# One word for eight experts, the state read behind the scores, the fill in pieces, a new order

## The chip, the cores and the metric

The kernel runs on one core of a Trainium2 chip. The metric is device time in microseconds (us), the median of several runs.

## The reference, cut to what matters

```python
x = x + retention(x); x = layernorm(x); x = layernorm(x + ffn(x)), with x of 8 x 1024 x 256, f32

def retention(x, wq, wk, wv, wg, wo):            # 8 heads, keys of 32, values of 64
    q, k, v, g = x @ wq, x @ wk * 32 ** -0.5, x @ wv, x @ wg
    qr, kr = rotate(q), rotate(k)                # by position: q * cos + every_two(q) * sin
    qk = einsum('bhik,bhjk->bhij', qr, kr) * mask    # causal, decaying per head
    qk = qk / clip(abs(qk.sum(-1, keepdims=True)), 1.0, None)
    out = einsum('bhij,bhjd->bihd', qk, v)
    out = out * rsqrt(mean(out * out, -1, keepdims=True) + 1e-5)
    return (silu(g) * out) @ wo

def ffn(x):                                      # 8 routed experts, 2 shared, hidden 128
    logits = x @ router_w + router_b
    gates = softmax(logits with all but the two largest at -inf)
    expert = lambda x, w1, w3, w2: (silu(x @ w1) * (x @ w3)) @ w2
    return sum over e of gates[e] * expert_e(x) + both shared experts of x
```

## The kernel before

The 8192 rows are worked on in 64 tiles of 128. Retention goes chunk by chunk (8 tiles a sequence): the scores within a tile come from one product, what lies before the tile from a running state of 32 x 65 per head, which the output product adds in. Matrix products are split into a high and a low part, three matmuls each. Eight tiles make a block: its rows are routed, scattered to one of two row buffers in HBM (sorted by expert, in 23 tiles of one expert each, taken in pairs), loaded back, put through their expert, stored, gathered by row, weighted and normalised. The row buffers are filled with harmless rows once at the start, so that slots that nobody uses hold numbers. Every engine's instruction order is fixed when the kernel is built: a list scheduler in `orders()` takes each part's assumed duration (`WEIGHT`), its predecessors and a due time (`DUE`) and lays out the queues and the four shared PSUM banks; each engine then runs its queue strictly in that order.

Of the kernel before, what the change touches and what calls it, by code (L numbers as in the profile page):

```python
# [11 lines left out]
HEADS, KD, HD = 8, 32, 64  # L12
# [11 lines left out]
HE = HD + 1  # L24
# [13 lines left out]
class Block:  # L38
    def __init__(self, r):
# [9 lines left out]
PAIRS = sum(b.pairs for b in BLOCK)  # L49
MAXTILES = max(b.tiles for b in BLOCK) + 1  # L50
ROWS = max(b.pairs for b in BLOCK) * 2 * P
BLOCK_OF_TILE = [b for b in BLOCK for _ in range(b.nt)]
BLOCK_OF_PAIR = [b for b in BLOCK for _ in range(b.pairs)]


X1_RING, BASE_RING, GATHERS, LISTS = 12, 20, 3, 3

CONST_WIDTHS = [("key_scale", HEADS), ("cos", CHUNKS * KD), ("sin", CHUNKS * KD), ("causal", P),
                ("per_chunk", HG), ("per_chunk_inv", HG), ("rowsum", CHUNKS * HEADS), ("ident", P),
                ("before", P), ("ones", P), ("full_tiles", MAXNT), ("below", EXPERTS * EXPERTS),  # L60
                ("tile_index", MAXTILES)]
CONST_AT, _at = {}, 0
for _name, _width in CONST_WIDTHS:
# [6 lines left out]
WEIGHT = {  # L70
# [10 lines left out]

DUE = {"XS": -1.5, "QK": -1.3, "V": 0, "G": -0.4, "ROT": -0.9, "QKT": -3.3, "SCORES": -0.2, "OUT": 0, "STATE": 0, "NORM": 0.4, "YT": -0.2, "WO": 0.3, "X1": 1, "X1T": 0.1,
       "LOGITS": 0.6, "ROUTE1": 0.4, "ROUTE2": -0.8, "ROUTE3": 0.9, "SCAT": 1.9, "SH": 3, "SW": 3, "RT": 3.4, "RH": 2.9, "RU": 3.2, "RW": 3.4, "GATH": 2.4, "COMB": 4.4, "FIN": 3.8}
LANDING, SIGNAL, PATIENCE, PAIR_PACE = 2.6, 0.1, 0.25, 0.95

# [8 lines left out]
def all_steps():  # L94
# [13 lines left out]
    step("sync", "ROUTER", 0, -1.6)  # L108
    step("sync", "FILL", 0, 0.5)
    for h in range(NT // 2):  # L110
        step("sync", "XL", h, 2 * h - 9, ("gpsimd", "XS", 2 * h - 3))
        step("sync", "RL", h, 2 * h - 2.5, ("vector", "WO", 2 * h - 3))
    for t in range(NT):
        c = t % CHUNKS
        at = lambda part: t + DUE[part]
        state = t - 1 if c else -1
# [17 lines left out]
        step("scalar", "G", t, at("G"), ("tensor", "G", t), ("vector", "OUT", t - 1))  # L134
        step("tensor", "SCORES", t, at("SCORES"), ("scalar", "QKT", t), ("vector", "OUT", t - 1))
        step("vector", "SCORES", t, at("SCORES"), ("tensor", "SCORES", t))
        step("tensor", "OUT", t, at("OUT"), ("vector", "SCORES", t), ("scalar", "V", t), ("vector", "STATE", state))
        step("scalar", "OUT", t, at("OUT"), ("tensor", "OUT", t), ("vector", "OUT", t - 1))
        step("vector", "OUT", t, at("OUT"), ("scalar", "OUT", t), ("scalar", "G", t), ("tensor", "YT", t - 1))
        step("gpsimd", "OUT", t, at("OUT"), ("vector", "OUT", t), ("vector", "NORM", t - 1))  # L140
        if updated >= 0:
            step("tensor", "STATE", t, at("STATE"), ("vector", "ROT", t), ("scalar", "V", t), ("tensor", "OUT", t - 1))
            step("vector", "STATE", t, at("STATE"), ("tensor", "STATE", t), ("tensor", "OUT", t if c else t - 1))
        step("vector", "NORM", t, at("NORM"), ("gpsimd", "OUT", t))
# [13 lines left out]
        step("vector", "LOGITS", t, at("LOGITS"), ("tensor", "LOGITS", t), ("vector", "WEIGH", b.r - 1))  # L158
        step("gpsimd", "SCAT", t, b.end + DUE["SCAT"] + 0.25 * (t - b.at), ("vector", "ROUTE2", b.r), ("sync", "FILL", 0, 8.0),
             ("sync", "LD", BLOCK[b.r - 2].pair0 + BLOCK[b.r - 2].pairs - 1 if b.r >= 2 else -1, LANDING))  # L160
    for b in BLOCK:
        at = lambda part: b.end + DUE[part]
        old = BLOCK[b.r - LISTS] if b.r >= LISTS else None
# [29 lines left out]
    for j in range(NT // 2):  # L193
# [16 lines left out]
        step("vector", "FIN", j, due + DUE["FIN"], ("gpsimd", "COMB", j))  # L210
        step("sync", "FIN", j, due + DUE["FIN"], ("vector", "FIN", j))
    return steps


# [104 lines left out]
def retention_moe_kernel(nc, x, xT, w_att, w_wo, w_ffn, w_router, b_router, consts, out):  # L319
# [6 lines left out]
    with ExitStack() as ctx:  # L326
# [67 lines left out]
        slots = sb("slots", [P, LISTS, MAXNT, 2], i32)  # L394
        gates = sb("gates", [P, LISTS, MAXNT, 2])
        passed, expert_of = sb("passed", [1, MAXTILES, EXPERTS]), sb("expert_of", [1, MAXTILES])
        tile_expert = sb("tile_expert", [1, LISTS, MAXTILES], i32)

# [105 lines left out]
        def _(sp):  # L504
# [35 lines left out]
            for part, t in schedule_of("sync"):  # L540
                if part == "WL":
                    load_weight(t)
                elif part == "CONST":
                    sp.dma_start(cst[:, :], consts).then_inc(s_cst, 16)
                elif part == "ROUTER":
                    sp.dma_start(wr[:, :, :], w_router).then_inc(s_router, 16)
                    sp.dma_start(br[:, :], b_router).then_inc(s_router, 16)
                elif part == "FILL":

                    for i in range(2):  # L550
                        sp.dma_start(xg[i], x[0:ROWS, :]).then_inc(s_fill, 16)
                elif part == "XL":
                    load_xT(t)
                elif part == "RL":
                    load_x(t)
                elif part == "LD":
                    load_rows(t)
                elif part == "RW":
                    store_rows(t)
                elif part == "FIN":  # L560
                    sp.wait_ge(result_sb, 2 * (t + 1))
                    sp.dma_start(out_v[t], base[:, ring(2 * t, BASE_RING), :]).then_inc(s_out[t % (BASE_RING // 2)], 16)
# [4 lines left out]
        def _(pe):  # L567
# [28 lines left out]
            for part, t in schedule_of("tensor"):  # L596
# [24 lines left out]
                elif part == "SCORES":  # L621
                    pe.wait_ge(qkT_sb, 3 * (t + 1))
                    if t:
                        pe.wait_ge(gated_sb, t)
                    for h in range(HEADS):
                        r, m = h % 4, h // 4
                        last = pe.matmul(S[:, r, m * P:(m + 1) * P], qkT[r * KD:(r + 1) * KD, t % 2, HG + m, :],  # L627
                                         qkT[r * KD:(r + 1) * KD, t % 2, m, :], start=True, stop=True,
                                         tile_position=(r * KD, 0))
                    last.then_inc(scores_ps, 1)  # L630
                elif part == "OUT":
                    pe.wait_ge(v_sb, HEADS * (t + 1))
                    pe.wait_ge(scores_sb, 2 * t + 1)
                    for r in (2, 3, 0, 1):
                        if r == 0:
                            pe.wait_ge(scores_sb, 2 * t + 2)
                        for m in range(HG):
                            last = pe.matmul(S[:, r, OUT][:, m * HE:(m + 1) * HE], scores[:, r, m, :], v[:, t % 2, 4 * m + r, :],  # L638
                                             start=(m == 0), stop=(c == 0), skip_group_check=True)
                    if c:  # L640
                        pe.wait_ge(state_sb, HG * updates(t - 1))
                        for m in range(HG):
                            for r in range(4):
                                rows = slice(r * KD, (r + 1) * KD)
                                last = pe.matmul(S[:, r, OUT][:, m * HE:(m + 1) * HE], qkT[rows, t % 2, m, :], state[rows, m, :],
                                                 start=False, stop=True, tile_position=(r * KD, 0), skip_group_check=True)
                    last.then_inc(out_ps, 1)
# [58 lines left out]
                elif part == "RT":  # L706
# [7 lines left out]
                    if t == b.pair0:  # L714
                        pe.wait_ge(experts_sb, b.r + 1)
                        if b.r == 0:
                            pe.wait_ge(w_low, len(parts))
                    i = 2 * (t - b.pair0)
                    experts[t] = [pe.value_load(tile_expert[0:1, b.r % LISTS, i + j:i + j + 1], min_val=0, max_val=EXPERTS - 1)
                                  for j in range(width(t))]  # L720
                elif part == "RH":
                    pe.wait_ge(rx_low, t + 1)
                    for j, e in enumerate(experts[t]):
                        pairs = [(a[:, t % 2, KC * j + k, :], w13_of(w, e, k)) for k in range(KC)
# [8 lines left out]
                elif part == "RW":  # L733
                    pe.wait_ge(rhT_low, t + 1)
                    for j, e in enumerate(experts.pop(t)):
                        pairs = [(rhT_h[:, j, :], w2_of(wf_h, e)), (rhT_l[:, j, :], w2_of(wf_h, e)),
# [115 lines left out]
        def _(pool):  # L852
            def scatter(t):
                b = BLOCK_OF_TILE[t]
                if t == b.at:
                    pool.wait_ge(slots_sb, b.r + 1)
                    if b.r == 0:
                        pool.wait_ge(s_fill, 32)
                    if b.r >= 2:
# [69 lines left out]
        def _(dve):  # L929
# [47 lines left out]
            def place(b):  # L977
                nt, at, n = b.nt, scanned(b), b.tiles
                rows = slice(SCANPAD, SCANPAD + nt)
# [28 lines left out]
                if b.r >= LISTS:  # L1008
# [5 lines left out]
                dve.tensor_tensor(slots[:, b.r % LISTS, 0:nt, 0], slot_sum[:, 0:nt], slot_b[:, 0:nt], ALU.subtract).then_inc(slots_sb, 1)  # L1014
                dve.tensor_scalar(tile_expert[:, b.r % LISTS, 0:n], expert_of[:, 0:n], float(EXPERTS - 1), None, ALU.min)\
                    .then_inc(experts_sb, 1)

# [38 lines left out]
            def state_update(t, c):  # L1056
                dve.wait_ge(state_ps, updates(t))
                new = bank("STATE", t)[:, 0:HG * HE].rearrange("p (m e) -> p m e", m=HG)
                if c == 0:
                    if t:  # L1060
                        dve.wait_ge(out_ps, t)
                    dve.tensor_copy(state[:, :, :], new).then_inc(state_sb, HG)
                else:
                    dve.wait_ge(out_ps, t + 1)
                    dve.wait_ge(state_sb, HG * updates(t - 1))
# [143 lines left out]
def shape_constants():  # L1209
# [28 lines left out]
    t["below"] = every(np.arange(EXPERTS)[None, :] < np.arange(EXPERTS)[:, None])  # L1238
    t["tile_index"] = every(np.arange(MAXTILES))
    return np.concatenate([t[name].reshape(P, width) for name, width in CONST_WIDTHS], 1).astype(f)  # L1240

# [37 lines left out]
```

## Time and profile before

| what | before |
|---|---|
| median of 3 runs | 1317.26 us (1317.03 to 1318.83) |
| the profiled execution's own time | 1317.41 us |
| its span in the profile | 1315.8 us |
| TensorE matmul (PE) busy | 1156.7 us (88%) |
| TensorE weight load (PEld) busy | 1025.1 us (78%) |
| VectorE (DVE) busy | 900.7 us (68%) |
| ScalarE (ACT) busy | 608.7 us (46%) |
| GpSimd (POOL) busy | 605.9 us (46%) |
| first matmul at | 13.68 us |
| no matmul in the last stretch | 1283 to 1316 us |

Busy times are those of one profiled execution and overlap between engines; a row of the timeline has its start, its length, the engine, the line, what it writes and reads, and in brackets the idle time before it with what ended it.

### The profile page before, as it was taken

The numbers are of one execution on the slowest core, as the hardware profiler recorded it, in microseconds if no ns is written. First come the engines' busy times: TensorE is split into PE (matmuls) and PEld (weight loads), VectorE is DVE, ScalarE is ACT, GpSimd is POOL, SyncE is SP. The second block draws the span as 40 slices with busy tenths as digits, with TensorE's granted clock in tenths as the row PEclk, the third lists the DMA queues.
The fourth block names the chain that finished last, engine by engine and source line by source line (L and its number), as shares of the span: only waits on it lengthen the run. The fifth ranks groups of instructions, "written<-read, shape, count | busy, mean of one in ns | idle before, by whom it ended". The sixth has DMA issues, their size and how long they took to land. (4 is left out here: it accounts for less than half of the span.)

```text
span 1315.8 us, 29964 instructions
## 1 busy us (share of the span) xinstructions
PE 1156.7 (88%) x10048; PEld 1025.1 (78%) x10048; DVE 900.7 (68%) x2406; ACT 608.7 (46%) x1752; POOL 605.9 (46%) x620
## 2 busy tenths in 40 slices
PE   2799989998999989999899989999899998998570
PEld 2688878887888878888788878888788877888460
DVE  1776866666687757877588666877578775886364
ACT  1745445444355444544445544554445444454240
POOL 1333382227543356436454265433564364533625
PEclk9799999999999989999899998999899998999795
DMA  9300021213232223322233132322233222322553
GB/s 330 113 25 26 18 96 49 73 58 107 71 110 85 84 82 101 106 65 78 86 98 111 57 116 62 108 87 81 85 101 105 66 77 85 89 90 84 173 163 100
DMA packets 87199, 121.84 MB, mean 93 GB/s; under 512 B 9264, under 2 KB 72752, under 8 KB 86960
## 3 DMA queue, kind: packets, MB, share of 16 engines
q1 hardware_dynamic: 74768, 86.37, 20.7%
q0 software_dynamic: 12288, 33.57, 8.2%
q8 instruction: 89, 1.46, 0.5%
q14 instruction: 54, 0.44, 0.1%
HBM read 70.62 MB, written 55.57 MB: 96 GB/s over the span
## 5 line engine op out<-in xcount | busy, mean ns | idle before, releaser
L876 POOL DMA_INDIRECT back<-yg,slots x128 | 128.2, 1002 | 80.8 <-issue 54.4
L908 POOL TENSOR_TENSOR rms<-meansq,minus_half 128x8 f32<-128x8 f32 x64 | 107.1, 1674 | 118.5 <-DVE meansq L1053 118.1
L586 PE MATMUL R<-watt_h,x_h 128*128 128x512 f32 x384 | 138.8, 444 | 22.5 <-POOL x_l L893 14.1
L864 POOL DMA_INDIRECT xg<-x,slots x128 | 128.7, 1006 | 53.3 <-issue 32.9
L902 POOL TENSOR_TENSOR qk_w<-qk_raw,cst 128x512 f32<-128x512 f32 x64 | 84.6, 1321 | 129.8 <-ACT qk_raw L762 124.9
L771 ACT ACTIVATE v<-R,cst 128x64 f32<-128x64 f32 x512 | 112.7, 344 | 66.6 <-PE R L586 66.6
L638 PE MATMUL S<-v,scores 128*128 128x65 f32 x1024 | 125.4, 276 | 3.6 <-issue 1.8
L638 PEld LDWEIGHTS S<-v,scores 128*128 128x128 f32 x1024 | 121.3, 194 | 7.4 <-issue 4.8
L586 PE MATMUL R<-watt_l,x_h 128*128 128x512 f32 x384 | 124.1, 405 | 0.0
L893 POOL TENSOR_TENSOR x_l<-xraw,x_h 128x256 fp32r<-128x256 f32 x64 | 49.7, 776 | 161.5 <-ACT x_h L750 161.3
L586 PE MATMUL R<-watt_h,x_l 128*128 128x512 f32 x384 | 123.3, 403 | 0.0
L586 PE MATMUL R<-wf_h,rx_h 128*128 x344 | 104.8, 305 | 2.1 <-DVE rx_l L1169 1.1
L586 PE MATMUL R<-wf_l,rx_h 128*128 x344 | 98.4, 286 | 0.0
L586 PE MATMUL R<-wf_h,rx_l 128*128 x344 | 98.4, 286 | 0.0
L586 PEld LDWEIGHTS R<-watt_h,x_h 128*128 128x128 f32 x384 | 63.3, 199 | 37.3 <-issue 14.2
L586 PEld LDWEIGHTS R<-watt_l,x_h 128*128 128x128 f32 x384 | 75.6, 197 | 18.5
L586 PEld LDWEIGHTS R<-watt_h,x_l 128*128 128x128 f32 x384 | 74.1, 193 | 18.0
L1094 DVE TENSOR_TENSOR scores<-S,cst 128x512 f32<-128x512 f32 x128 | 81.8, 680 | 6.6 <-PE S L627 6.6
L848 ACT ACTIVATE ry<-R 128x512 f32<-128x512 f32 x83 | 48.9, 590 | 67.5 <-PE R L586 66.4
L841 ACT ACTIVATE rhT_h<-R 128x256 fp32r<-128x256 f32 x88 | 33.4, 379 | 97.1 <-PE R L731 96.7
L919 POOL TENSOR_TENSOR hid_l<-hid,hid_h 128x256 fp32r<-128x256 f32 x64 | 47.6, 745 | 63.9 <-ACT hid_h L821 63.6
L1169 DVE TENSOR_TENSOR rx_l<-R,rx_h 128x512 fp32r<-128x512 f32 x87 | 57.9, 667 | 23.6 <-ACT rx_h L827 22.5
(181 smaller groups left out, 3198.6 us busy)
## 6 DMA issues: line engine op xcount, KB each, us to landing
xr<-xg SPq DMA_DIRECT2D x88, 256.0 KB, 3.0
yg<-ry SPq DMA_DIRECT2D x88, 256.0 KB, 2.2
xraw<-xT SPq DMA_DIRECT2D x32, 256.0 KB, 2.6
xres<-x SPq DMA_DIRECT2D x32, 256.0 KB, 3.0
out<-base SPq DMA_DIRECT2D x32, 256.0 KB, 2.8
base<-w_ffn SPq DMA_DIRECT2D x10, 384.0 KB, 3.6
xg<-x,slots POOLq DMA_INDIRECT x128
back<-yg,slots POOLq DMA_INDIRECT x128
```

Source lines behind the costliest of these rows:

```text
L586: last = pe.matmul(o, lhsT, rhs, start=(k == 0), stop=(k == len(pairs) - 1))
L638: last = pe.matmul(S[:, r, OUT][:, m * HE:(m + 1) * HE], scores[:, r, m, :], v[:, t % 2, 4 * m + r, :], start=(m == 0), stop=(c == 0), ski ...
L771: act.activation(v[:, t % 2, h, 0:HD], bank("V", t)[:, h * HD:(h + 1) * HD], ACT.Copy, scale=key_scale[:, h:h + 1]).then_inc(v_sb, 1)
L848: act.activation(ry[:, t % 2, 0:n, :], bank("RW", t)[:, 0:n * D].rearrange("p (j n) -> p j n", n=D), ACT.Copy)\
L864: pool.indirect_dma_start(xg[b.r % 2], bass.IndirectOffsetOnAxis(ap=slots[:, b.r % LISTS, t - b.at, i:i + 1], axis=0), x1[:, t % X1_RING, ...
L876: pool.indirect_dma_start(back[:, t % GATHERS, i, :], None, yg[b.r % 2][0:b.tiles * P, :], bass.IndirectOffsetOnAxis(ap=slots[:, b.r % LIS ...
L893: pool.tensor_tensor(x_l[:, t % 2, :, :], xraw[:, t // 2 % 2, :, t % 2 * P:(t % 2 + 1) * P], x_h[:, t % 2, :, :].bitcast(f32), ALU.subtrac ...
L902: pool.tensor_tensor(heads(qk_w[:, :]), heads(qk_raw[:, :]), sin[:, c:c + 1, :].to_broadcast([P, 2 * HEADS, KD]), ALU.mult).then_inc(qk_si ...
L908: pool.tensor_tensor(rms[:, :], meansq[:, :], minus_half[:, :], ALU.pow).then_inc(rms_sb, 1)
L919: pool.tensor_tensor(hid_l[:, e, :], hid[:, e, :], hid_h[:, e, :].bitcast(f32), ALU.subtract).then_inc(hid_low, 1)
L1094: dve.tensor_tensor(scores[:, 2 * m:2 * m + 2, :, :].rearrange("p b m n -> p (b m) n"), S[:, 2 * m:2 * m + 2, 0:2 * P].rearrange("p b (m n ...
L1169: dve.tensor_tensor(rx_l[:, t % 2, 0:n, :], bank("RT", t)[:, 0:n * P].rearrange("p (k n) -> p k n", n=P), rx_h[:, t % 2, 0:n, :].bitcast(f ...
```

## The change

Four things change together. (1) The expert numbers of a block's tiles are packed on VectorE into words of eight (three bits each); TensorE's queue loads one word for eight tiles and shifts and masks its registers, where it loaded one number per tile. (2) The matmuls of the queries with the running state are issued in the scores' part, start the accumulation there, and the weighted values add to it; the state may be updated as soon as the scores' part is done, and the scores' part waits for the state of the tile before. (3) The fill of the two row buffers, two transfers before, is eight transfers of 768 rows, each ordered 3.5 us (as assumed) behind the one before and behind the sixth weight part. (4) The assumed durations, due times and pace are new, parts of one kind keep their order, and the due times of the last block's tiles run ahead by a factor `RUSH`.

```diff
@@ -47,18 +47,22 @@
 PAIRS = sum(b.pairs for b in BLOCK)
-MAXTILES = max(b.tiles for b in BLOCK) + 1
+DIGITS = 8
+WORDS = -(-max(b.tiles for b in BLOCK) // DIGITS)
+MAXTILES = WORDS * DIGITS
 ROWS = max(b.pairs for b in BLOCK) * 2 * P
...
+FILLS = 8
+FILL_ROWS = 2 * ROWS // FILLS
 X1_RING, BASE_RING, GATHERS, LISTS = 12, 20, 3, 3
...
                 ("before", P), ("ones", P), ("full_tiles", MAXNT), ("below", EXPERTS * EXPERTS),
-                ("tile_index", MAXTILES)]
+                ("tile_index", MAXTILES), ("digit", MAXTILES)]
 CONST_AT, _at = {}, 0
@@ -68,8 +72,8 @@
 WEIGHT = {
-    "tensor": {"QK": 1.4, "V": 1.4, "G": 1.4, "QKT": 0.44, "SCORES": 0.77, "OUT": 2.3, "STATE": 0.6, "YT": 0.44, "WO": 1.43,
-               "X1T": 0.22, "LOGITS": 0.45, "ROUTE1": 0.45, "SH": 1.43, "SW": 1.43, "RT": 0.7, "RH": 1.45, "RU": 0.25, "RW": 0.75},
+    "tensor": {"QK": 1.4, "V": 1.4, "G": 1.4, "QKT": 0.44, "SCORES": 1.45, "OUT": 1.8, "STATE": 0.8, "YT": 0.44, "WO": 1.43,
+               "X1T": 0.22, "LOGITS": 0.45, "ROUTE1": 0.45, "SH": 1.43, "SW": 1.43, "RT": 0.45, "RH": 1.45, "RU": 0.25, "RW": 0.75},
     "scalar": {"XS": 0.41, "WEIGHT": 0.85, "QK": 0.8, "V": 2.0, "G": 0.6, "QKT": 1.0, "OUT": 0.6, "YT": 0.6, "X1T": 0.8,
@@ -79,9 +83,9 @@
-DUE = {"XS": -1.5, "QK": -1.3, "V": 0, "G": -0.4, "ROT": -0.9, "QKT": -3.3, "SCORES": -0.2, "OUT": 0, "STATE": 0, "NORM": 0.4, "YT": -0.2, "WO": 0.3, "X1": 1, "X1T": 0.1,
-       "LOGITS": 0.6, "ROUTE1": 0.4, "ROUTE2": -0.8, "ROUTE3": 0.9, "SCAT": 1.9, "SH": 3, "SW": 3, "RT": 3.4, "RH": 2.9, "RU": 3.2, "RW": 3.4, "GATH": 2.4, "COMB": 4.4, "FIN": 3.8}
-LANDING, SIGNAL, PATIENCE, PAIR_PACE = 2.6, 0.1, 0.25, 0.95
+DUE = {"XS": -1.8, "QK": -2.1, "V": -0.1, "G": 0, "ROT": -0.4, "QKT": -4.1, "SCORES": -1.1, "OUT": 0.7, "STATE": 0.4, "NORM": 0.5, "YT": 0.5, "WO": -0.1, "X1": -0.8, "X1T": -1.7,
+       "LOGITS": -1.1, "ROUTE1": 0, "ROUTE2": -1.2, "ROUTE3": 2.6, "SCAT": 0.1, "SH": 3, "SW": 4.1, "RT": 2.1, "RH": 2.5, "RU": 3.7, "RW": 4.4, "GATH": 2.9, "COMB": 6.3, "FIN": 4.5}
+LANDING, SIGNAL, PATIENCE, PAIR_PACE, RUSH = 2.6, 0.1, 0.1, 0.8, 0.65
@@ -106,13 +110,14 @@
     step("sync", "ROUTER", 0, -1.6)
-    step("sync", "FILL", 0, 0.5)
+    for i in range(FILLS):
+        step("sync", "FILL", i, 1.5 + 6.0 * i / FILLS, ("sync", "FILL", i - 1, 3.5), ("vector", "WEIGHT", FIRST_PARTS + 1))
     for h in range(NT // 2):
...
         c = t % CHUNKS
-        at = lambda part: t + DUE[part]
+        at = lambda part: t - RUSH * max(0, t - NT + BLOCK[-1].nt) + DUE[part]
         state = t - 1 if c else -1
@@ -132,15 +137,15 @@
         step("scalar", "G", t, at("G"), ("tensor", "G", t), ("vector", "OUT", t - 1))
-        step("tensor", "SCORES", t, at("SCORES"), ("scalar", "QKT", t), ("vector", "OUT", t - 1))
+        step("tensor", "SCORES", t, at("SCORES"), ("scalar", "QKT", t), ("vector", "OUT", t - 1), ("vector", "STATE", state))
         step("vector", "SCORES", t, at("SCORES"), ("tensor", "SCORES", t))
-        step("tensor", "OUT", t, at("OUT"), ("vector", "SCORES", t), ("scalar", "V", t), ("vector", "STATE", state))
+        step("tensor", "OUT", t, at("OUT"), ("vector", "SCORES", t), ("scalar", "V", t))
         step("scalar", "OUT", t, at("OUT"), ("tensor", "OUT", t), ("vector", "OUT", t - 1))
...
             step("tensor", "STATE", t, at("STATE"), ("vector", "ROT", t), ("scalar", "V", t), ("tensor", "OUT", t - 1))
-            step("vector", "STATE", t, at("STATE"), ("tensor", "STATE", t), ("tensor", "OUT", t if c else t - 1))
+            step("vector", "STATE", t, at("STATE"), ("tensor", "STATE", t), ("tensor", "SCORES", t if c else t - 1))
         step("vector", "NORM", t, at("NORM"), ("gpsimd", "OUT", t))
@@ -156,10 +161,10 @@
         step("vector", "LOGITS", t, at("LOGITS"), ("tensor", "LOGITS", t), ("vector", "WEIGH", b.r - 1))
-        step("gpsimd", "SCAT", t, b.end + DUE["SCAT"] + 0.25 * (t - b.at), ("vector", "ROUTE2", b.r), ("sync", "FILL", 0, 8.0),
+        step("gpsimd", "SCAT", t, ended(b) + DUE["SCAT"] + 0.25 * (t - b.at), ("vector", "ROUTE2", b.r), ("sync", "FILL", FILLS - 1, 6.0),
              ("sync", "LD", BLOCK[b.r - 2].pair0 + BLOCK[b.r - 2].pairs - 1 if b.r >= 2 else -1, LANDING))
     for b in BLOCK:
-        at = lambda part: b.end + DUE[part]
+        at = lambda part: ended(b) + DUE[part]
         old = BLOCK[b.r - LISTS] if b.r >= LISTS else None
@@ -209,7 +214,17 @@
         step("sync", "FIN", j, due + DUE["FIN"], ("vector", "FIN", j))
+    last = {}
+    for key in sorted(steps, key=lambda k: k[2]):
+        if key[:2] in last:
+            steps[key].after.append(last[key[:2]])
+        last[key[:2]] = key
     return steps
+def ended(b):
+    return b.end - RUSH * b.nt if b is BLOCK[-1] else b.end
...
@@ -547,8 +564,8 @@
-                    for i in range(2):
-                        sp.dma_start(xg[i], x[0:ROWS, :]).then_inc(s_fill, 16)
+                    rows = slice(t // 2 * FILL_ROWS, (t // 2 + 1) * FILL_ROWS)
+                    sp.dma_start(xg[t % 2][rows, :], x[rows, :]).then_inc(s_fill, 16)
                 elif part == "XL":
@@ -622,11 +639,19 @@
                         pe.wait_ge(gated_sb, t)
+                    if c:
+                        pe.wait_ge(state_sb, HG * updates(t - 1))
                     for h in range(HEADS):
...
                                          tile_position=(r * KD, 0))
+                    if c:
+                        for m in range(HG):
+                            for r in range(4):
+                                rows = slice(r * KD, (r + 1) * KD)
+                                last = pe.matmul(S[:, r, OUT][:, m * HE:(m + 1) * HE], qkT[rows, t % 2, m, :], state[rows, m, :],
+                                                 start=(m == 0), stop=False, tile_position=(r * KD, 0), skip_group_check=True)
                     last.then_inc(scores_ps, 1)
@@ -636,14 +661,7 @@
                             last = pe.matmul(S[:, r, OUT][:, m * HE:(m + 1) * HE], scores[:, r, m, :], v[:, t % 2, 4 * m + r, :],
-                                             start=(m == 0), stop=(c == 0), skip_group_check=True)
-                    if c:
-                        pe.wait_ge(state_sb, HG * updates(t - 1))
-                        for m in range(HG):
-                            for r in range(4):
-                                rows = slice(r * KD, (r + 1) * KD)
-                                last = pe.matmul(S[:, r, OUT][:, m * HE:(m + 1) * HE], qkT[rows, t % 2, m, :], state[rows, m, :],
-                                                 start=False, stop=True, tile_position=(r * KD, 0), skip_group_check=True)
+                                             start=(c == 0 and m == 0), stop=True, skip_group_check=True)
                     last.then_inc(out_ps, 1)
@@ -715,12 +733,16 @@
                             pe.wait_ge(w_low, len(parts))
-                    i = 2 * (t - b.pair0)
-                    experts[t] = [pe.value_load(tile_expert[0:1, b.r % LISTS, i + j:i + j + 1], min_val=0, max_val=EXPERTS - 1)
-                                  for j in range(width(t))]
+                    for j in range(width(t)):
+                        i = 2 * (t - b.pair0) + j
+                        if i % DIGITS == 0:
+                            word = pe.value_load(tile_expert[0:1, b.r % LISTS, i // DIGITS:i // DIGITS + 1], min_val=0,
+                                                 max_val=EXPERTS ** DIGITS - 1)
+                        experts[t, j] = (word >> 3 * (i % DIGITS)) & (EXPERTS - 1)
                 elif part == "RH":
                     pe.wait_ge(rx_low, t + 1)
-                    for j, e in enumerate(experts[t]):
+                    for j in range(width(t)):
+                        e = experts[t, j]
                         pairs = [(a[:, t % 2, KC * j + k, :], w13_of(w, e, k)) for k in range(KC)
...
@@ -975,7 +998,7 @@
             def place(b):
-                nt, at, n = b.nt, scanned(b), b.tiles
+                nt, at, n = b.nt, scanned(b), MAXTILES
                 rows = slice(SCANPAD, SCANPAD + nt)
@@ -1012,8 +1035,12 @@
                 dve.tensor_tensor(slots[:, b.r % LISTS, 0:nt, 0], slot_sum[:, 0:nt], slot_b[:, 0:nt], ALU.subtract).then_inc(slots_sb, 1)
-                dve.tensor_scalar(tile_expert[:, b.r % LISTS, 0:n], expert_of[:, 0:n], float(EXPERTS - 1), None, ALU.min)\
-                    .then_inc(experts_sb, 1)
+                done(dve.scalar_tensor_tensor(digits[:, :], expert_of[:, :], float(EXPERTS - 1), const("digit")[0:1, :], ALU.min,
+                                              ALU.mult))
+                after()
+                done(dve.tensor_reduce(words[:, :], digits[:, :].rearrange("p (w d) -> p w d", d=DIGITS), AX.X, ALU.add))
+                after()
+                dve.tensor_copy(tile_expert[:, b.r % LISTS, :], words[:, :]).then_inc(experts_sb, 1)
@@ -1058,10 +1085,10 @@
                     if t:
-                        dve.wait_ge(out_ps, t)
+                        dve.wait_ge(scores_ps, t)
                     dve.tensor_copy(state[:, :, :], new).then_inc(state_sb, HG)
                 else:
-                    dve.wait_ge(out_ps, t + 1)
+                    dve.wait_ge(scores_ps, t + 1)
                     dve.wait_ge(state_sb, HG * updates(t - 1))
...
```

## Rows read from the trace of the kernel before

**Rows 1.** Timeline of ScalarE, 0 to 45 us.
```profile
16.65 0.66 ACT L762 ACTIVATE qk_raw<-R 128x256 f32<-128x256 f32 x2 [4.24 <-PE R L586]
32.62 1.06 ACT L754 ACTIVATE wo_h<-base 128x1024 fp32r<-128x1024 f32 x1 [15.31 <-DMA base<-w_wo]
```

**Rows 2.** Timeline of TensorE, 0 to 60 and 1205 to 1284 us.
```profile
37.34 1.11 PE L619 MATMUL R<-cst,qk 128*128 128x128 f32 x4 [15.03 <-ACT gate L777]
...
1233.34 1.08 PE L710 MATMUL R<-cst,xr 128*128 128x128 f32 x4 [9.86 <-DMA xr<-xg]
```

**Rows 3.** Busy time by stretch: PE, PEld, DVE, ACT, POOL, granted clock, DMA share, GB/s.
```profile
0.00:33.00 33.00, 8.62 (x30) 6.61 (x30) 4.37 (x4) 6.11 (x9) 4.28 (x15) 0.91 0.94 330
...
329.00:658.00 329.00, 307.13 (x2703) 273.87 (x2703) 232.62 (x631) 157.46 (x462) 161.56 (x164) 0.96 0.28 87
658.00:987.00 329.00, 308.61 (x2692) 274.52 (x2693) 239.32 (x648) 159.09 (x464) 164.10 (x164) 0.97 0.29 91
...
1217.00:1250.00 33.00, 17.61 (x119) 15.41 (x119) 12.92 (x33) 8.57 (x19) 20.47 (x22) 0.79 0.57 173
```

More of the change, by code:

```diff
@@ L396, in retention_moe_kernel @@
         passed, expert_of = sb("passed", [1, MAXTILES, EXPERTS]), sb("expert_of", [1, MAXTILES])
-        tile_expert = sb("tile_expert", [1, LISTS, MAXTILES], i32)
+        digits, words = sb("digits", [1, MAXTILES]), sb("words", [1, WORDS])
+        tile_expert = sb("tile_expert", [1, LISTS, WORDS], i32)
         hid = sb("hid", [P, 2, 2 * P])
@@ L734, in _ @@
                     pe.wait_ge(rhT_low, t + 1)
-                    for j, e in enumerate(experts.pop(t)):
+                    for j in range(width(t)):
+                        e = experts.pop((t, j))
                         pairs = [(rhT_h[:, j, :], w2_of(wf_h, e)), (rhT_l[:, j, :], w2_of(wf_h, e)),
@@ L857, in scatter @@
                     if b.r == 0:
-                        pool.wait_ge(s_fill, 32)
+                        pool.wait_ge(s_fill, 16 * FILLS)
                     if b.r >= 2:
@@ L1239, in shape_constants @@
     t["tile_index"] = every(np.arange(MAXTILES))
+    t["digit"] = every(float(EXPERTS) ** (np.arange(MAXTILES) % DIGITS))
     return np.concatenate([t[name].reshape(P, width) for name, width in CONST_WIDTHS], 1).astype(f)
```

## The prediction

> TensorE bounds the kernel. In the middle it is busy 307.13 of 329 us and 308.61 of 329 us [rows 3], so what counts is what closes its holes, or adds to them.
>
> The first hole is at the start. ScalarE finishes the first query and key copies at 17.3 us and then waits 15.31 us for the output projection's weights [rows 1]; the gate and value copies stand behind that wait in its queue, and TensorE, out of banks, stands still for 15.03 us until 37.34 us [rows 2]. The DMA engines are 94% busy over those 33 us [rows 3]: the weights share them with the fill of both row buffers, which is 6.3 MB by the code. The change issues the fill in eight pieces, only once six weight parts are split. The hole should shrink to 2 to 4 us; I count 12 us.
>
> The second hole is near the end. The last block's rows come back from the scatter late, TensorE waits 9.86 us for them and resumes at a low clock [rows 2]: the stretch has it busy 17.61 us of 33 at a granted clock of 0.79 [rows 3]. Pulling the last block's attention ahead leaves earlier work for this gap. I count 8 us. The final gather and output after TensorE's end stay.
>
> In the middle no TensorE work is taken away: the state's matmuls only move from behind the weighted values to behind the scores, so the output has one wait fewer. One word for eight experts spares most of the register loads in TensorE's queue, and the slots are now found from vector work that is slightly longer. With the new order I count 6 us, which is uncertain.
>
> Sum: 1317 - 12 - 8 - 6 = 1291 us.
>
> Strongest way to the other side: the scores must now wait for the state of the tile before, and with the new order the middle waits more. If the idle time of the two middle stretches (21.87 and 20.39 us) doubled [rows 3], the time would be 1317 - 20 + 42 = 1339 us.
>
> I predict 1291 us, 1272 to 1308 us. Chances: faster 0.9, within 0.2% 0.04, slower 0.06.

## The result and the profile after

| what | before | after |
|---|---|---|
| median | 1317.8 us (1317.03 to 1318.83) | 1241.39 us (1239.04 to 1241.82) |
| span of the profiled execution | 1315.8 us | 1239.7 us |
| TensorE matmul (PE) busy | 1156.7 us (88%) | 1117.5 us (90%) |
| TensorE weight load (PEld) busy | 1025.1 us (78%) | 1016.2 us (82%) |
| VectorE, ScalarE, GpSimd busy | 900.7, 608.7, 605.9 us | 902.0, 609.3, 600.4 us |

The ratio is 0.9416, 95% interval 0.9400 to 0.9432: 76 us faster. Both programs run 10048 matmuls, which count 39 us less busy time after, and the other engines are as busy as before.

To see where the 76 us came from, take two marks that both traces have: the start of the last matmul of the weighted values (line 638 before, 663 after) of tile 0 and of tile 56, the first of the last block. Marks are read from one profiled execution of each kernel.

| stretch | before | after | shorter by |
|---|---|---|---|
| start, to tile 0 | 46.6 us | 29.7 us | 16.9 us |
| middle, tile 0 to tile 56 | 1008.1 us | 972.8 us | 35.3 us |
| end, from tile 56 | 261.1 us | 237.2 us | 23.9 us |

The middle as one stretch, before and then after (columns as in [rows 3]):

```profile
46.60:1054.70 1008.10, 948.03 (x8364) 840.75 (x8364) 722.17 (x1928) 491.58 (x1446) 474.68 (x474) 0.97 0.26 81
```

```profile
29.70:1002.50 972.80, 924.95 (x8444) 842.53 (x8443) 730.19 (x1950) 499.44 (x1466) 469.86 (x475) 0.98 0.28 89
```

Of the 35.3 us, only 12.2 are idle time of TensorE (60.1 us before, 47.9 after); 23.1 are time that counted as busy, although the changed kernel does 80 matmuls more ahead of the second mark. At one matmul in some 0.12 us these 80 are about 9 us of work (an estimate), by which the middle gained more and the end less than the table says. The granted clock differs little: the traces have TensorE at the lower of its two levels for 52 us of the middle before and 41 us after, some 5 us of the 35 if it does half the work there (an estimate).

The busy time by stretch of the changed kernel (columns as in [rows 3]):

```profile
0.00:33.00 33.00, 17.54 (x94) 14.19 (x95) 14.81 (x17) 18.99 (x43) 6.57 (x17) 0.90 0.81 279
33.00:66.00 33.00, 30.96 (x321) 27.17 (x320) 29.52 (x70) 19.15 (x54) 14.53 (x13) 1.00 0.49 179
329.00:658.00 329.00, 310.15 (x2843) 284.15 (x2842) 254.52 (x684) 168.69 (x489) 169.21 (x173) 0.98 0.30 94
658.00:987.00 329.00, 313.06 (x2826) 286.59 (x2825) 255.29 (x679) 171.17 (x497) 161.22 (x165) 0.98 0.30 93
1114.00:1147.00 33.00, 25.15 (x188) 23.32 (x187) 21.02 (x66) 12.76 (x31) 22.70 (x25) 0.95 0.57 187
```

Against [rows 3]: the first 33 us hold 94 matmuls instead of 30. The mean granted clock over 33 to 66 us is 1.00; in the kernel before it was 0.73:

```profile
33.00:66.00 33.00, 25.67 (x210) 20.56 (x210) 25.18 (x41) 23.72 (x62) 11.98 (x9) 0.73 0.36 111
```

The two middle stretches hold 2843 and 2826 matmuls where the kernel before had 2703 and 2692, 5% more, although PE busy rose only from 307.13 and 308.61 to 310.15 and 313.06 us. Near the end no stretch is as empty as the 17.61 of 33 us of before.

The start in ScalarE's and then TensorE's timeline of the changed kernel, to be laid beside [rows 1] and [rows 2]:

```profile
16.55 1.06 ACT L777 ACTIVATE wo_h<-base 128x1024 fp32r<-128x1024 f32 x1
...
22.57 0.60 ACT L800 ACTIVATE gate<-R 128x512 f32<-128x512 f32 x1
```

```profile
22.16 0.63 PE L636 MATMUL R<-cst,qk 128*128 128x128 f32 x4 [0.45 <-issue]
...
24.02 0.73 PE L646 MATMUL S<-qkT 32*128 32x128 f32 x16 [0.86 <-ACT qkT L808]
```

ScalarE no longer waits for the output projection's weights (no bracket at 16.55 us, where it was 15.31 us). TensorE goes on with the transposes of queries and keys at 22.16 us, not at 37.34 us.

TensorE's waits in the changed kernel (released engine, tile and line, the releaser; us in total, times, longest):

```profile
PE R L603 <- POOL x_l L916: 29.2, 7, 13.0
PE R L679 <- DVE y L1133: 13.3, 10, 1.6
PE R L691 <- DVE x L1158: 12.4, 9, 2.4
...
PE S L646 <- ACT qkT L808: 1.5, 2, 0.9
...
PE R L603 <- issue: 0.6, 2, 0.4
...
PE R L636 <- issue: 0.5, 1, 0.5
```

Of the first line, 13.0 us lie ahead of the first matmul. The wait of 9.86 us for the last block's rows is not among them, and the scores' part (line 646), which now waits for the state as well, waited 1.5 us in all.

### The profile page after: what moved, and what is told of

It reads as the page before. It is cut to its first block, busy times and chain, and to the rows that moved or that the text cites. A ratio compares the mean times of both kernels' runs of the same rounds, so it can differ in the third digit from the quotient of the medians.

```text
span 1239.7 us, 29850 instructions
## 1 busy us (share of the span) xinstructions
PE 1117.5 (90%) x10048; PEld 1016.2 (82%) x10048; DVE 902.0 (73%) x2422; ACT 609.3 (49%) x1752; POOL 600.4 (48%) x620
## 4 chain that ended last, share of the span: by engine, by line
PE 34%; POOL 13%; issue 8%; DVE 6%; DMA 1%; ACT 1%; POOLq 0%; DVEq 0%; ACTq 0%
PE R L603 22%; POOL xg L887 5%; POOL back L899 4%; PE S L663 3%; PE R L728 1%; PE S L603 1%; POOL rms L931 1%; PE R L636 1%; DVE base L1218 1%; PE R L698 1%; PE S L646 1%; POOL qk_w L925 1%; PE R L679 1%; DMA back<-yg,slots 1%; PE R L691 1%
## 5 line engine op out<-in xcount | busy, mean ns | idle before, releaser
L663 PE MATMUL S<-v,scores 128*128 128x65 f32 x1024 | 128.8, 281 | 1.1 <-DVE scores L1121 1.1
L663 PEld LDWEIGHTS S<-v,scores 128*128 128x128 f32 x1024 | 126.4, 201 | 2.0 <-issue 1.3
L785 ACT ACTIVATE qk_raw<-R 128x256 f32<-128x256 f32 x128 | 42.2, 382 | 112.6 <-PE R L603 112.5
L603 PE MATMUL R<-wf_h,rx_h 128*128 x308 | 94.5, 307 | 0.8 <-DVE base L1191 0.4
L603 PEld LDWEIGHTS R<-watt_h,x_h 128*128 128x128 f32 x384 | 60.8, 195 | 38.4 <-issue 17.2
L603 PE MATMUL R<-wf_l,rx_h 128*128 x308 | 87.7, 285 | 0.0
L603 PE MATMUL R<-wf_h,rx_l 128*128 x308 | 87.6, 285 | 0.0
L814 ACT ACTIVATE squares<-S 128x520 f32<-128x520 f32 x64 | 38.8, 606 | 77.3 <-PE S L663 77.3
L871 ACT ACTIVATE ry<-R 128x512 f32<-128x512 f32 (+1 forms) x88 | 51.0, 579 | 52.1 <-PE R L603 50.6
```

What stands on the lines that cost most here:

```text
L603: last = pe.matmul(o, lhsT, rhs, start=(k == 0), stop=(k == len(pairs) - 1))
L785: act.activation(dst[:, :, a, :], src[:, :, 1 - a, :], ACT.Copy).then_inc(qk_copied, 1)
L871: act.activation(ry[:, t % 2, 0:n, :], bank("RW", t)[:, 0:n * D].rearrange("p (j n) -> p j n", n=D), ACT.Copy)\
```

## The experiments

The ratios are to runs of the kernel before on the same chip (medians of 1313.84 to 1315.88 us). Differences in ratio are turned into us with the 1317.8 us of the kernel before; each ratio has an interval of some 0.002 to 0.004 either way, so such a difference is good to 3 to 6 us. In plain medians, without the ratio, the distances to the changed kernel are 1 to 7 us smaller. Stretches, waits and busy times come from one profiled execution of each kernel.

### One load per tile again

```diff
-                        if i % DIGITS == 0:
-                            word = pe.value_load(tile_expert[0:1, b.r % LISTS, i // DIGITS:i // DIGITS + 1], ...)
-                        experts[t, j] = (word >> 3 * (i % DIGITS)) & (EXPERTS - 1)
+                        experts[t, j] = pe.value_load(tile_expert[0:1, b.r % LISTS, i + j:i + j + 1], ...)
```

(and VectorE writes one number per tile again, without the packing)

> The changed kernel with one expert number per tile again (184 register loads in TensorE's queue in place of 24, vector work as before); every queue's order stays that of the changed kernel. Theory 1, the register loads cost TensorE time: in the trace of the kernel before, the two loads of a pair hold its queue for about 1.3 us from the start of the first load to the next instruction, of which the matmuls already handed on hide about 0.7 us; at 0.3 to 0.5 us for each of 92 pairs the time becomes 1241 + 28 to 46 = 1269 to 1287 us. Theory 2, the loads hide behind the matmuls and the middle was won by the new order and the state's new place: at most 1250 us.

Measured: 1251.02 us, ratio 0.9523 (0.9499 to 0.9547), 14 us slower than the changed kernel. Between the theories: the loads cost time, but half of what theory 1 had. The waits view names it: "issue" is time in which TensorE waited for nothing that the profile shows. Its lines in this kernel:

```profile
PE R L603 <- issue: 8.1, 21, 0.7
...
PE S L663 <- issue: 2.2, 5, 0.5
PE S L603 <- issue: 1.7, 3, 0.8
...
PE S L646 <- issue: 0.6, 1, 0.6
PE R L691 <- issue: 0.4, 2, 0.2
```

They sum to 13.0 us, 11.9 more than the 1.1 us in the changed kernel (its two "issue" lines above).

### The words alone, on the kernel before

```diff
+                        if i % DIGITS == 0:
+                            word = pe.value_load(tile_expert[0:1, b.r % LISTS, i // DIGITS:i // DIGITS + 1], ...)
+                        experts[t, j] = (word >> 3 * (i % DIGITS)) & (EXPERTS - 1)
```

(in place of the load per tile, and with the packing on VectorE)

> The kernel before with the expert numbers in words and nothing else changed; every queue's order stays that of the kernel before. Theory 1 (register loads): 1318 - 28 to 46 = 1272 to 1290 us. Theory 2 (order and state): 1308 us or more.

Measured: 1294.39 us, ratio 0.9855 (0.9823 to 0.9888), 19 us faster than the kernel before; again between the two. The "issue" lines of the kernel before, and then the only one of this kernel:

```profile
PE R L586 <- issue: 13.2, 35, 0.7
...
PE R L731 <- issue: 3.1, 4, 1.0
...
PE S L638 <- issue: 1.8, 7, 0.4
...
PE S L731 <- issue: 1.0, 1, 1.0
PE S L586 <- issue: 0.8, 2, 0.4
...
PE R L710 <- issue: 0.4, 1, 0.4
```

```profile
PE R L589 <- issue: 1.9, 6, 0.3
```

20.3 us of them shrink to 1.9 us: 18.4 us, close to the 19 us of the time. That they agree so well is in part luck, since TensorE's waits for the low part of the loaded rows (`rx_l`, VectorE) rose from 2.9 to 9.4 us. The marks put 15.1 us of the gain in the middle (993.0 us instead of 1008.1) and 8.2 us in the end (252.8 instead of 261.1). The loads themselves, in the kernel before and then in the changed one (duration in ns: least, median, most; first and last start):

```profile
L719 PEldq TENSOR_LOAD <-tile_expert x184: 293/301/892, 200.7 to 1273.9; - x184
```

```profile
L739 PEldq TENSOR_LOAD <-tile_expert x24: 297/307/594, 176.5 to 1180.3; - x24
```

160 loads fewer, 300 ns each in TensorE's queue; at 14 to 19 us, a load that is spared is worth some 0.09 to 0.12 us, so most of each is hidden; that matmuls already handed on hide it is the likely reading.

### The fill as two whole transfers

```diff
                 elif part == "FILL":
-                    rows = slice(t // 2 * FILL_ROWS, (t // 2 + 1) * FILL_ROWS)
-                    sp.dma_start(xg[t % 2][rows, :], x[rows, :]).then_inc(s_fill, 16)
+                    pass
                 elif part == "RL":
                     load_x(t)
+                    if t == 1:
+                        for i in range(2):
+                            sp.dma_start(xg[i], x[0:ROWS, :]).then_inc(s_fill, 16)
```

> The changed kernel with the fill as two whole transfers again, at the old place in the transfer queue (behind the second load of residual rows, ahead of the output projection's weights); all else is the changed kernel's. If the 17 us by which the first tile's output came earlier are the fill's and are kept to the end: 1254 to 1259 us. If later work swallows them, or the new order alone made them: at most 1246 us.

Measured: 1252.78 us, ratio 0.9540 (0.9517 to 0.9563), 16 us slower than the changed kernel. The hole is back, in ScalarE's and then in TensorE's timeline:

```profile
31.03 1.06 ACT L779 ACTIVATE wo_h<-base 128x1024 fp32r<-128x1024 f32 x1 [15.07 <-DMA base<-w_wo]
```

```profile
36.38 1.09 PE L638 MATMUL R<-cst,qk 128*128 128x128 f32 x4 [15.43 <-issue]
```

The mark of tile 0 is at 44.2 us (29.7 in the changed kernel, 14.5 earlier), and by the time of the whole kernel the loss is kept to the end.

### The old tables

```diff
-LANDING, SIGNAL, PATIENCE, PAIR_PACE, RUSH = 2.6, 0.1, 0.1, 0.8, 0.65
+LANDING, SIGNAL, PATIENCE, PAIR_PACE, RUSH = 2.6, 0.1, 0.25, 0.95, 0
```

(with `WEIGHT` and `DUE` of the kernel before, and without the `last` loop of `all_steps`)

> The changed kernel laid out with the assumed durations, due times, patience and pace of the kernel before, without RUSH and without the fixed order of parts of one kind; words, the state's place and the fill's pieces stay. Theory 1 (register loads; the tables matter for the last block, where the lead grew by about 25 us, and little elsewhere): 1241 + 15 to 30 = 1256 to 1271 us. Theory 2 (the new order made the middle too): 1241 + 40 to 60 = 1281 to 1301 us.

Measured: 1271.58 us, ratio 0.9671 (0.9646 to 0.9695), 34 us slower than the changed kernel: just above theory 1's range and below theory 2's. From tile 0 to 56 it took 987.9 us, 15 more than the changed kernel; from tile 56 on 254.8 us, 18 more. The tables matter in both. With the old tables the scheduler assumes 0.77 us for a scores' part that now holds the state's matmuls as well; what these wrong durations alone cost was not tried.

### The state back in the output's part

```diff
                 if part == "SCORES":
...
-                                last = pe.matmul(S[:, r, OUT][:, m * HE:(m + 1) * HE], qkT[rows, t % 2, m, :], state[rows, m, :],
-                                                 start=(m == 0), stop=False, tile_position=(r * KD, 0), skip_group_check=True)
                 elif part == "OUT":
...
+                        pe.wait_ge(state_sb, HG * updates(t - 1))
...
+                                last = pe.matmul(S[:, r, OUT][:, m * HE:(m + 1) * HE], qkT[rows, t % 2, m, :], state[rows, m, :],
+                                                 start=False, stop=True, tile_position=(r * KD, 0), skip_group_check=True)
```

(with the state update's waits, the scheduler's edges and the durations of SCORES and OUT that belong to it)

> The changed kernel with the queries' product with the state back in the output's part, as the last of its matmuls, with the waits and the assumed durations of the scores and the output that belong to it; words, fill and the other new tables stay, and the queues are laid out again from them. Theory 3, the parts add up: of 76 us, the words were worth 14, the fill 16 and the tables 33 us by the runs that undid them, so the state's place is worth the rest, and the ratio to the kernel before becomes 0.9416 + 0.006 to 0.013 (8 to 17 us more than the changed kernel). Theory 4, the undone parts overlap and the state's place is worth nothing by itself: ratio at most 0.945.

Measured: 1278.82 us, ratio 0.9709 (0.9672 to 0.9747), 39 us slower than the changed kernel, more than twice the top of theory 3. The parts don't add up: undone one by one they cost 14 + 16 + 34 + 39 = 103 us, and there are 76.

### RUSH 0

```diff
-LANDING, SIGNAL, PATIENCE, PAIR_PACE, RUSH = 2.6, 0.1, 0.1, 0.8, 0.65
+LANDING, SIGNAL, PATIENCE, PAIR_PACE, RUSH = 2.6, 0.1, 0.1, 0.8, 0
```

> The changed kernel with RUSH 0 in place of 0.65, so that the last block's tiles and its routing get the same due times as any other block's; TensorE's order is unchanged up to the output of tile 55, and that stretch should take as long as in the changed kernel. Theory 5, pulling the last block's attention ahead made the gain of about 20 us that the old tables lost behind tile 56: ratio to the kernel before 0.9416 + 0.010 to 0.018 (13 to 24 us more than the changed kernel), with a wait of some 9 us for the last block's rows in the end. Rival, the other new due times and the pace made that gain: ratio at most 0.945.

Measured: 1267.08 us, ratio 0.9636 (0.9616 to 0.9655), 29 us slower than the changed kernel, a little more than theory 5 had; the rival falls. From tile 56 on it took 265.3 us against 237.2. Two of TensorE's waits stand out (the longest is the last number):

```profile
PE S L603 <- POOL hid_l L942: 16.6, 1, 16.6
...
PE R L728 <- DMA xr<-xg: 11.2, 1, 11.2
```

The changed kernel has 3.8 us of the first and none of the second, so 24.0 of the 28.1 us by which the end grew are these two. GpSimd's timeline tells why, first in this kernel and then in the changed one:

```profile
1146.70 1.05 POOL L887 DMA_INDIRECT xg<-x,slots  x1 [2.50 <-DVE slots L1037]
...
1158.18 0.96 POOL L887 DMA_INDIRECT xg<-x,slots  x1 [0.30 <-issue]
1159.16 0.74 POOL L942 TENSOR_TENSOR hid_l<-hid,hid_h 128x256 fp32r<-128x256 f32 x1
...
1169.00 0.96 POOL L887 DMA_INDIRECT xg<-x,slots  x1 [0.30 <-issue]
```

```profile
1119.32 1.04 POOL L887 DMA_INDIRECT xg<-x,slots  x1 [1.84 <-DVE slots L1037]
...
1138.56 0.96 POOL L887 DMA_INDIRECT xg<-x,slots  x1 [0.30 <-issue]
```

The last block's slots are known, and its 16 scatters begin, at 1146.70 us here and at 1119.32 us in the changed kernel. Here the shared experts' low part (line 942, 1159.16 us), for which TensorE waits 16.57 us, stands behind ten scatters in GpSimd's queue, and the last rows are scattered only at 1169.00 us; TensorE, out of other work, then waits 11.2 us for them.

Without `RUSH` the other new numbers do little in all: against the kernel with the old tables (0.9671) this one (0.9636) is 5 us faster. It won 20 us in the middle (968.3 us instead of 987.9) and lost 10 in the end (265.3 instead of 254.8). `RUSH` turns that loss into a gain.

### Words and fill alone

```diff
                 elif part == "FILL":
...
-                    for i in range(2):
-                        sp.dma_start(xg[i], x[0:ROWS, :]).then_inc(s_fill, 16)
+                    rows = slice(t // 2 * FILL_ROWS, (t // 2 + 1) * FILL_ROWS)
+                    sp.dma_start(xg[t % 2][rows, :], x[rows, :]).then_inc(s_fill, 16)
...
+                        experts[t, j] = (word >> 3 * (i % DIGITS)) & (EXPERTS - 1)
```

(against the kernel before)

> The kernel before with the words and the fill in pieces; the state's place and the tables stay those of before, and so does the order of every queue but the transfers'. It is the fourth combination beside the changed kernel (both, ratio to the kernel before 0.9416), the one with the old tables (0.9671) and the one with the old place (0.9709). Theory 6, the place and the tables work only together: the words (0.0145 alone) and the fill (0.012) add up and each of the other two alone is worth next to nothing, so the ratio is 0.970 to 0.977. Theory 7, each has a worth of its own that adds up: 0.9671 + 0.9709 - 0.9416, so 0.990 or more.

Measured: 1279.58 us, ratio 0.9757 (0.9716 to 0.9797): inside theory 6, outside theory 7. All four kernels have the words and the fill in pieces:

| | old tables | new tables |
|---|---|---|
| state in the output's part | 0.9757; middle 995.6, end 255.3 us | 0.9709; middle 1009.9, end 243.7 us |
| state behind the scores | 0.9671; middle 987.9, end 254.8 us | 0.9416; middle 972.8, end 237.2 us |

Alone, the place is worth 0.0086 (11 us) and the tables 0.0048 (6 us, less than the intervals), together 0.0341 (45 us). The 27 us that are in neither alone are well above the intervals.

The middle of the kernel with neither, of the one with the old tables and of the one with the old place (columns as in [rows 3]; the changed kernel's line is the second of the middle as one stretch, above):

```profile
28.20:1023.80 995.60, 941.90 (x8364) 839.97 (x8363) 727.20 (x1941) 492.25 (x1455) 473.61 (x475) 0.98 0.28 86
```

```profile
27.70:1015.60 987.90, 931.31 (x8368) 831.51 (x8368) 727.92 (x1946) 488.54 (x1455) 479.36 (x475) 0.98 0.27 87
```

```profile
27.40:1037.30 1009.90, 954.53 (x8453) 852.80 (x8452) 729.99 (x1967) 498.99 (x1474) 474.75 (x476) 0.97 0.27 86
```

With the new tables some 80 to 90 matmuls more stand ahead of the second mark, so the lengths alone mislead: with the old place the middle got 14 us longer, but about 10 us of that is this work (an estimate at 0.12 us a matmul), and the profiled execution was 4 us above the median of its kernel. Matmuls per microsecond compare fairly: 8.40 with neither, 8.47 with the place alone, 8.37 with the tables alone, 8.68 with both (8.30 in the kernel before). So the new order gives the middle nothing with the old place and 2.5% with the new one: the order suits the place.

The busy share of the same stretches is 94.6, 94.3, 94.5 and 95.1%, so it hardly tells them apart. How gaps hide can be seen in three matmuls of an expert in the changed kernel's timeline (start, length):

```profile
646.20 0.28 PE L603 MATMUL R<-wf_h,rx_l 128*128 x1
646.32 0.28 PE L603 MATMUL R<-wf_l,rx_h 128*128 x1
646.43 0.28 PE L603 MATMUL R<-wf_h,rx_h 128*128 x1
```

Each counts 0.28 us, the next begins 0.11 to 0.12 us after it. The two largest of the waits that the kernel with the old place and the new tables has and the changed kernel has not:

```profile
PE R L690 <- DVE qk L1111: 8.3, 4, 2.9
...
PE R L603 <- DVE qk L1111: 3.3, 2, 2.4
```

These 11.6 us are for VectorE's rotation of queries and keys. Other waits are shorter there: in all its middle has 7.5 us more idle time than the changed kernel's and 29.6 us more that counts as busy.

The state's matmuls as such, before and after:

```profile
L645 PE MATMUL S<-state,qkT 32*128 32x65 f32 x896 | 40.0, 295 | 0.0
```

```profile
L653 PE MATMUL S<-state,qkT 32*128 32x65 f32 x896 | 32.5, 259 | 0.0
```

Issued right behind the scores' matmuls, which use the same 32-row tiles of the array, they keep TensorE busy for 32.5 us and not 40.0. The kernel with the new place and the old tables shows 32.5 us too, the three with the old place and words 38.2 to 38.3: some 6 us of the place's 11 are this. The traces also show the steps between kinds. The first of the state's matmuls starts 0.092 us (median) behind the last of the scores', and 0.205 us behind the last of the weighted values, which use the whole array; two of the weighted values are 0.112 us apart. The new place has fewer of the long steps, which can account for the rest of the 11 us.

## Why the prediction was wrong

The forecast was 1291 us (1272 to 1308), as 12 us from the fill, 8 from the end and 6 from the middle; it came to 1241.39 us. The direction and the mechanisms of start and end were right; the sum was three times too small, above all in the middle.

**The main cause of the outcome.** No one part made the 76 us. Added one after the other, by the ratios: the words and the fill in pieces, alone on the kernel before, brought it to 0.9757 of its time (32 us); the state's matmuls behind the scores as well, to 0.9671 (11 us more); the new durations, due times, pace and order of parts, with `RUSH` at 0, to 0.9636 (5 us more); `RUSH` at 0.65, to 0.9416 (29 us more). Each step is good to 3 to 6 us and depends on what was there before it: all the new tables with the state's matmuls at their old place gave 0.9709, only 6 us, where with the new place they gave 34.

**The fill (forecast 12 us).** Right, a little small. With the fill put back as two whole transfers at its old place the kernel was 16 us slower and ScalarE's wait for the output projection's weights was back at 15.07 us. The forecast left 2 to 4 us of hole; in the changed kernel TensorE's waits there are about 1 us each. TensorE also came back from 15 us of standing still at a lower clock: the mean granted clock over 33 to 66 us was 0.73 before, so about half of that time at the lower of its two levels, and 1.00 after.

**The end (forecast 8 us).** Right mechanism, mis-sized: counted from the first tile of the last block, tile 56, the kernel took 237.2 us instead of 261.1, 24 less. The forecast counted only the wait that the profile showed for the last block's rows, 9.86 us. Some of the 24 us is not the pull at all: the packed expert numbers alone shortened this stretch by 8 us, and about 9 us of TensorE's work (80 matmuls, an estimate) now stands ahead of it. With the factor `RUSH` set to 0 and all else kept, the stretch took 265.3 us and the kernel was 29 us slower: TensorE waited 16.6 us instead of 3.8 for GpSimd (whose queue had ten scatters ahead of the shared experts' work) and 11.2 us for the rows. `RUSH` let the last block's scatters begin at 1119.32 instead of 1146.70 us, 27.4 us earlier, which is about what the kernel gained. Part of that gain makes up for the other new numbers of the tables, without which the stretch took 254.8 us. The final gather and output behind TensorE's last matmul stayed, as forecast: 33.6 us before, 33.7 after.

**The middle (forecast 6 us).** This is the step that failed: "what counts is what closes its holes", with 307.13 busy us of 329 read as 22 idle us to win from in a stretch. From the last matmul of the weighted values of tile 0 to that of tile 56 the kernel became 35.3 us faster, but TensorE's idle time there shrank by only 12.2 us (60.1 to 47.9); the other 23.1 us had counted as busy, and 80 matmuls more were done. So the forecast missed most of the gain by looking at holes, and "no TensorE work is taken away" failed with it: the state's matmuls, only moved, kept TensorE busy for 32.5 us instead of 40.0. A matmul counts as busy for some 0.28 us here, while the next one starts 0.12 us after it; a queue that stops for less than the difference leaves no hole. On the busy share the Trainium skill, in "Perfetto Trace Analysis", section "Identifying the Most-Contended Engine", says that matmul busy share is no good measure of how near the limit TensorE is, and that the weight loads' busy share is one of two to use instead. The trace agrees: in the first of the two middle stretches weight loads were busy 273.87 of 329 us before and 284.15 after, a rise of 3.8% where matmul busy rose 1.0% and the matmuls done 5%. By parts, in one profiled execution each: the packed expert numbers alone made the middle 15.1 us shorter; they and the fill together 12.5 us; the state's new place with the new tables the other 22.8 us.

**The register loads (inside those 6 us).** Mis-sized, though the profile had it: the "issue" lines of TensorE's waits, time in which it waits for nothing that the profile shows, summed to 20.3 us in the kernel before, the words alone left 1.9 us of them, and they made it 19 us faster. Taken out of the changed kernel again they cost 14 us. That is 0.09 to 0.12 us for each of 160 loads of 0.30 us. My first theory after the result, 0.3 to 0.5 us for each pair of loads, was twice too high.

**The way to the other side** (the scores wait for the state and the middle slows) did not come: the scores' part waited 1.5 us in all for its operands, and the state's new place with the old tables was 11 us faster, not slower.

**What stays open.** Which of the new numbers in the tables makes the middle was not tried. In particular, the new place with the old tables kept assumed durations that belong to the old place (0.77 us for the scores' part, 2.3 us for the output's), so part of what the new tables gain with it may be these two numbers. What the old place meets under the new order beyond the 11.6 us of waits for VectorE's queries and keys is open too: most of it counts as busy time. The words and the fill add up within the intervals (0.0243 of the kernel's time together; 0.0145 for the words alone and 0.0124 for the fill, undone on the changed kernel).

## What to carry to other kernels

For a TensorE-bound stretch compare the same work: put two marks into both traces and count matmuls per microsecond and the weight loads' busy share between them. Idle time that closes can be a third of what is won, as here (12.2 of 35.3 us). Read the "issue" lines: they priced the register loads within some 2 us here (18.4 for 19, 11.9 for 14), in part by luck, since other waits grew by 6.5 us when the loads went. In a kernel with fixed orders a moved dependency and the order belong together: measure them as a pair, because each alone can be worth little.

## What the runs showed of the hardware that was not expected

- A load of one number into a TensorE register took 0.30 us in its queue, and sparing one was worth some 0.09 to 0.12 us (14 and 19 us for 160 loads) in a stream of matmuls 0.12 us apart.
- 896 matmuls of 32 rows and 65 columns kept TensorE busy for 32.5 us behind matmuls on the same tiles of the array, and for 38 to 40 us behind matmuls on the whole array. The first of them started 0.092 us behind the former and 0.205 us behind the latter.
- PE busy stayed between 94.3 and 95.1% of the middle in four kernels whose rate of matmuls differed by 4% (8.37 to 8.68 per us).
